# Three plain transfers in place of one with a repeated source, in a conditioned transformer block

## The diff under test

The helper that gave the repeated source of one transfer is replaced by one that issues three transfers of 32 rows each, to the three groups of 32 partitions. The counts that the semaphores are waited for rise accordingly (a transfer adds 16).

```diff
-                def last_rows(w):
-
-                    return w[None, 2 * P:HID].broadcast_to([3, REST, w.shape[1]])
+                def load_last_rows(dst, w, sem):
+                    for r in range(3):
+                        sp.dma_start(dst[r * REST:(r + 1) * REST, :], w[2 * P:HID, :]).then_inc(sem, 16)
...
-                sp.dma_start(wq_raw_c[0:CB, :], last_rows(w_qkv)).then_inc(wqc_in, 16)
+                load_last_rows(wq_raw_c, w_qkv, wqc_in)
...
-                sp.dma_start(wp_raw_c[0:CB, :], last_rows(w_proj)).then_inc(wp_in, 16)
-                sp.dma_start(w1_raw_c[:, :], last_rows(w1)).then_inc(w1_in, 16)
+                load_last_rows(wp_raw_c, w_proj, wp_in)
+                load_last_rows(w1_raw_c, w1, w1_in)
...
-                act.wait_ge(wp_in, 48)
+                act.wait_ge(wp_in, 80)
...
-                act.wait_ge(w1_in, 32)
+                act.wait_ge(w1_in, 64)
...
-                dve.wait_ge(wqc_in, 32)
+                dve.wait_ge(wqc_in, 64)
```

## What the kernel has to compute

```python
mod = jax.nn.swish(c) @ w_mod + b_mod
sh_msa, sc_msa, g_msa, sh_mlp, sc_mlp, g_mlp = jnp.split(mod, 6, axis=1)
xn = _ln(x) * (1 + sc_msa[:, None, :]) + sh_msa[:, None, :]
qkv = xn @ w_qkv + b_qkv
qkv = qkv.reshape(B, N, 3, NH, HD).transpose(2, 0, 3, 1, 4)
q, k, v = (qkv[0], qkv[1], qkv[2])
q = _ln(q, g_q)
k = _ln(k, g_k)
attn = jax.nn.softmax(jnp.einsum('bhqd,bhkd->bhqk', q, k) * HD ** (-0.5), axis=-1)
o = jnp.einsum('bhqk,bhkd->bhqd', attn, v)
o = o.transpose(0, 2, 1, 3).reshape(B, N, H) @ w_proj + b_proj
x = x + g_msa[:, None, :] * o
xn2 = _ln(x) * (1 + sc_mlp[:, None, :]) + sh_mlp[:, None, :]
h = jax.nn.gelu(xn2 @ w1 + b1, approximate=True)
x = x + g_mlp[:, None, :] * (h @ w2 + b2)
```

## Where the time went without the edit

| what | value |
|---|---|
| median of 3 runs | 146.41 us (145.86, 146.41, 147.08) |
| span of the profiled execution, slowest of 8 cores | 144.6 us (139.8 to 144.6 us over the cores) |
| time of that execution by itself | not recorded; the runs above are the times there are |
| TensorE matmul, weight load | 121.3 us (84%), 97.7 us (68%) |
| VectorE, ScalarE, GpSimd | 83.3 us (58%), 73.7 us (51%), 50.0 us (35%) |
| chain that ended last | TensorE 63%, DMA 12%, VectorE 8%, ScalarE 5%, issue 5%, SyncE's queue 3% |
| DMA | 5445 packets, 8.59 MB, mean 59 GB/s |

### One profiled run, no edit

One profiled execution on the slowest core, in us unless ns is written; L12 is line 12 of the kernel. 1 busy time (PEld: TensorE's weight loads), 2 busy tenths in 40 slices (PEclk: granted clock), 3 DMA queues, 4 the chain that ended last, 5 costly groups with the idle time before them and its releaser, 6 DMA issues.

```text
span 144.6 us, 3109 instructions; the slowest of 8 cores (139.8 to 144.6 us)
## 1 busy us (share of the span) xinstructions
PE 121.3 (84%) x1004; PEld 97.7 (68%) x1004; DVE 83.3 (58%) x195; ACT 73.7 (51%) x125; POOL 50.0 (35%) x67
## 2 busy tenths in 40 slices
PE   3906992499779999999789499999889999999990
PEld 3805891389578996657534147545878999989990
DVE  2137039996888668896879865365443665050013
ACT  2100007502924999375679445957947248435530
POOL 3008004921040710599999300001016063443420
PEclk9985699757968999999999879999999999999998
DMA  2799995121069340000000000000000000020002
GB/s 19 120 231 233 174 173 136 72 79 68 0 204 373 129 161 0 7 0 2 0 7 0 0 2 6 1 5 0 0 2 2 5 0 0 5 82 0 0 0 82
DMA packets 5445, 8.59 MB, mean 59 GB/s; under 512 B 1032, under 2 KB 3892, under 8 KB 5431
## 3 DMA queue, kind: packets, MB, share of 16 engines
q1 hardware_dynamic: 4989, 8.38, 22.6%
q10 hardware_dynamic: 442, 0.03, 0.3%
HBM read 7.79 MB, written 0.59 MB: 58 GB/s over the span
## 4 chain that ended last, share of the span: by engine, by line
PE 63%; DMA 12%; DVE 8%; ACT 5%; issue 5%; SPq 3%; DVEq 1%; ACTq 0%
DMA wq_raw<-in_L_cond_w_qkv 12%; PE ps_a L408 5%; PE ps_c L283 4%; PE ps_a L283 4%; PE ps_a L462 3%; PE ps_d L462 3%; PE ps_a L361 2%; DVE max_parts L980 2%; PE ps_b L532 2%; DVE neg_max L965 2%; PE ps_d L532 2%; PE ps_d L539 2%; PE ps_b L533 2%; PE ps_d L510 2%; PE ps_b L539 2%
## 5 line engine op out<-in xcount | busy, mean ns | idle before, releaser
L965 DVE TENSOR_REDUCE neg_max<-ps_a 128x2 f32<-128x512 f32 x32 | 21.4, 687 | 6.0 <-PE ps_a L408 5.2
L1150 POOL TENSOR_TENSOR g_lo<-squares,g_hi 128x256 fp32r<-128x256 f32 x17 | 12.8, 756 | 21.5 <-ACT g_hi L749 21.1
L283 PE MATMUL ps_b<-ident 128*128 128x128 f32 x100 | 15.5, 315 | 2.4 <-POOL ident L1160 2.4
L283 PEld LDWEIGHTS ps_b<-ident 128*128 128x128 f32 x100 | 14.3, 225 | 3.3 <-issue 3.2
L1127 POOL TENSOR_TENSOR rstd<-var_eps,neg_half 128x2 f32<-128x2 f32 x4 | 2.8, 692 | 33.5 <-DVE var_eps L858 33.5
L408 PE MATMUL ps_a<-kT,qT 54*128 54x256 f16 x64 | 11.8, 282 | 2.4 <-DVE neg_max L965 2.2
L1153 POOL TENSOR_TENSOR w_lo<-w_raw,w_hi 128x864 fp32r<-128x864 f32 (+1 forms) x5 | 11.3, 2283 | 0.4 <-POOL wp_c L1204 0.2
L725 ACT ACTIVATE probs<-ps_c,score_scale 128x1024 f32<-128x1024 f32 x8 | 8.9, 1112 | 2.9 <-PE ps_c L448 2.9
L725 ACT ACTIVATE probs<-ps_b,score_scale 128x1024 f32<-128x1024 f32 x8 | 8.9, 1112 | 2.2 <-PE ps_b L448 2.1
L408 PEld LDWEIGHTS ps_a<-kT,qT 54*128 54x128 f16 x64 | 3.9, 96 | 8.6 <-issue 6.7
L356 PE MATMUL ps_a<-wq_hi,t_hi 128*128 128x432 f32 x8 | 3.3, 557 | 6.6 <-ACT wq_hi L769 4.9
(11 more groups left out here) (242 smaller groups left out, 342.1 us busy)
## 6 DMA issues: line engine op xcount, KB each, us to landing
wm<-in_L_cond_w_mod SPq DMA_DIRECT2D x1, 1296.0 KB, 20.8
w_raw<-in_L_cond_w SPq DMA_DIRECT2D x1, 1296.0 KB, 10.6
w_raw<-in_L_cond_w SPq DMA_DIRECT2D x1, 1152.0 KB
wq_raw<-in_L_cond_w_qkv SPq DMA_DIRECT2D x3, 288.0 KB, 18.1
wm<-in_L_cond_w_mod SPq DMA_DIRECT2D x1, 648.0 KB
res<-in_x SPq DMA_DIRECT2D x2, 288.0 KB, 12.9
gates<-gates_scratch SPq DMA_DIRECT2D x2, 288.0 KB, 3.5
out_x<-gated SPq DMA_DIRECT2D x4, 144.0 KB, 1.8
```

Of the source, the lines that this page charges most:

```text
L283: pe.matmul(dst[:, 0:P], ident[:, :], ident[:, :], start=True, stop=True)
L965: dve.tensor_reduce(neg_max[s][:, quad // 2, qt, parity, j:j + 2], ps_a[:, BANK * parity:BANK * (parity + 1)].rearrange("p (j n) -> p j n" ...
L1150: pool.tensor_tensor(g_lo[s][:, m, :], g_full[:, n % G_BUFS, :], g_hi[s][:, m, :].bitcast(F32), ALU.subtract).then_inc(g_lo_kept, 1)
```

## Forecast, written ahead of the run

The arrival of the first weights, loads into `wq_raw` until 24.31 us, was taken to bound the kernel. The terms -4.6 - 1.0 + 0.6 = -5.0 us gave 141.4 us, with a range of 138.6 to 145.0 us.

## Timing with the edit

The kernel now needs 3.3% less time.

| | before | after |
|---|---|---|
| median | 146.18 us (145.86 to 147.08, 4 runs) | 140.85 us (140.84, 140.84, 140.86, 147.79) |
| ratio after to before | | 0.9667, 95% interval 0.9606 to 0.9727 |
| profiled execution: its own time, span of its slowest core | not recorded, 144.6 us | 140.84 us, 139.3 us |
| spans over the eight cores | 139.8 to 144.6 us | 135.3 to 139.3 us |
| chain that ended last | TensorE 63%, DMA 12% (into `wq_raw`) | TensorE 69%, DMA 8% (into `wm`) |

The kernel is 3.3% faster. All eight cores end earlier, by 2.7 to 7.4 us and 4.3 us in the mean; the slowest span falls by 144.6 - 139.3 = 5.3 us. The slowest core is core 5 before and core 7 after, so a difference between these two also holds what differs between cores.

A forecast was written before the change was run, and what follows sets the result against it.

The forecast's parts named there:

- Which load was waited for: At the kernel's start: the chain of waits runs through the loads into `wq_raw` until 24.31 us.
- The bytes of the tail: DMA slices 7 to 9: 0.79 MB moved at one to two tenths busy, close to the three repeated loads' 0.88 MB.
- About three engines: DMA: a transfer with a source repeated three times is put on some three of sixteen engines, 108 KB on each.
- Where the weights were expected: Loads into `wq_raw`: the landing at 24.3 us should come to 15 to 18 us.
- What binds next: After the weights: the first activation, transposed at 17.13 us, binds, and VectorE's `t_full` could follow it.
- the start of `t_full`: VectorE: `t_full` moves from 21.71 to 17.13 us, 4.6 us earlier, nearly all on the chain.
- The 0.6 us taken off for issues and mixing: Whole forecast: 0.6 us of the gain lost to issues and mixing with later loads.
- TensorE's clock: First projection's matmuls at 27.42 us: less idling after warm-up, no slow beginning (1.78 against 1.05 us for four); 1 us gained.
- TensorE busy without a pause from `t_full` on: From `t_full` on: VectorE and TensorE are busy without a pause, so nearly all of the 4.6 us counts.
- The other side: DMA: 32 rows spread no better, two more issues of about half a microsecond delay the rest; 147.3 us; slower by over 1% 0.04.

## Looking back

### Why the prediction was right where it was, and the terms that were mis-sized

**Main cause.** The repeated source of the last rows of `w_qkv` had an outermost dimension of three, and the transfer ran on about three of the sixteen DMA engines. The loads issued behind it, its bias and the even loads of `w_qkv`, ended late with it. VectorE stood idle for 5.79 us, until 20.58 us, for the repeated rows and their bias; with the split it begins on them at 14.29 us. The last of the even loads landed at 24.31 us; with the split it was in by 17.6 us. With the split for `w_qkv` alone the kernel took 141.81 us (ratio 0.9733), with the split for the two later weights alone 145.17 us (1.0013), beside 145.62 us before. One transfer of 96 rows in one run took 140.66 us (0.9717); one of three groups of 32 different rows, 146.41 us (1.0108); both load other rows than the reference wants and serve for their times alone. So neither the number of transfers nor the repeated reading costs the time, but the short outermost dimension. The number of engines is read from shares (0.20 x 16 = 3.2 while 73 GB/s flowed, after the early transfer was in); no row names the engines.

The Trainium skill states this, in "DMA: Bandwidth & Descriptors", section "Rules for kernel authors": an outermost dimension of c below 16, such as a leading broadcast of c copies, confines the whole DMA to at most c engines. The trace agrees, by the 3.2 engines' worth of work and the four times just given.

**Which load was waited for.** The prediction let the kernel wait for the even loads until 24.31 us, as the printed chain does. That chain reaches `t_c` over a wait (L1048) that in VectorE's program stands behind `t_c` and `t_lo`. VectorE's rows show no wait from 20.58 us to the end of `t_lo`, the low part of the modulated activation, at 29.20 us, and the matmuls that need `t_lo` (L361) begin at 29.35 us:

```profile
27.35 1.85 DVE L883 TENSOR_TENSOR t_lo<-t_full,t_hi 128x512 fp32r<-128x512 f32 x1
...
29.35 1.78 PE L361 MATMUL ps_a<-wq_hi,t_lo 128*128 128x432 f32 x4 [0.15 <-DVE t_lo L883]
```

So the wait that came first was that for the repeated rows and their bias, at 20.58 us. On three of the eight cores before (1, 2 and 6), and with the two later weights alone split, the printed chain goes through them too. The even loads were close behind: ScalarE, which waited until 24.31 us for the last of them, then worked on the weights with one pause of 0.17 us. What they would have cost by themselves was not tried. The sum of the prediction went by VectorE's wait in front of the repeated rows, so it did not suffer.

**The bytes of the tail.** The prediction took the 0.79 MB that flowed at one to two tenths from 25.3 to 36.2 us for the three repeated loads, 0.88 MB. The early one cannot be among them, since VectorE read its rows from 20.58 us on; the two later ones are 0.55 MB. With these two split, a tail at a share of 0.18 to 0.21 was still there from 27 to 30 us, made of loads issued behind the early one. About three engines was right; that the two sums of bytes lay close was chance.

**Where the weights were expected.** The prediction had the landing of 24.3 us come to 15 to 18 us. Measured: 17.6 us at the latest on the slowest core. That step held there; the other cores' bounds go up to 18.9 us (core 3).

**What binds next.** The prediction said that the transposes of the first activation would bind `t_full`, the modulated activation, then. They do: `t_full` waits 1.09 us for them, and the chain begins with the weights of the first modulation.

**First mis-sized term: the start of `t_full`.** It was put at 21.71 - 17.13 = 4.6 us earlier; it came 21.71 - 17.96 = 3.75 us earlier. The transposes had been taken as fixed, but on the slowest core they ended at 16.23 + 1.54 = 17.77 us instead of 17.13: the first matmul of the modulation, which waits for its weights, began at 12.85 and not at 12.28 us. Over the eight cores of the changed kernel these weights land between 10.1 and 13.3 us, so this bound shifts from core to core. Each core compared with itself, `t_full` came 0.8 to 4.3 us earlier, 2.7 us in the mean. The 0.6 us taken off for issues and mixing was meant for such losses; it was 0.85 us between the two slowest cores.

**Second mis-sized term: TensorE's clock.** 1 us was expected from matmuls that no longer begin slowly; it was 2.1 us. The first projection, from L361 to the end of its last matmuls, took 29.35 to 36.43 us before, 7.08 us, and takes 25.43 to 30.39 us now, 4.96 us. Its last matmuls before and after:

```profile
35.87 0.56 PE L375 MATMUL ps_b<-wq_c,t_c 98*128 98x432 f32 x2
```

```profile
29.83 0.56 PE L375 MATMUL ps_b<-wq_c,t_c 98*128 98x432 f32 x2
```

The prediction had looked at one slow group of four matmuls, L356 at 1.78 us. Three more followed it (1.78, 1.65 and 1.65 us, now 1.02, 0.95 and 0.94 us), and L356 itself gave nothing, since TensorE now waits 0.85 us for `t_lo` behind it. On the eight cores this stretch took 5.5 to 7.7 us before and takes 4.96 to 4.98 us now. Nor was TensorE busy without a pause from `t_full` on, as the prediction also said: before, it stood idle for 4.92 us in front of L356, and the granted clock was 0.50 (the level of 1.2 GHz) from 28 to 32 us. Now the warm-up runs up to L356 and the clock is 1.00 (2.4 GHz) from 20 to 32 us. On the slowest cores of the other kernels it was alike: 0.50 for a while behind idle times of 5.02 us (the two later weights alone split) and 3.49 us (three groups of 32 different rows), and 1.00 there where that idle time was 0.15 us or nothing (`w_qkv` alone split, 96 rows in one run). So the shorter projection goes with the clock. That the idle time is what cost the clock is not shown: in front of the matmuls of the first modulation TensorE stood idle for 5.36 us before and for 5.83 us now, and the clock from 12 to 16 us was 0.50 before and is 1.00 now.

**The sum on the chain.** 3.75 us at `t_full`, 0.17 us more up to L361 (7.64 us between the two before, 7.47 us now) and 2.12 us in the first projection make 6.04 us; 0.72 us are given back from there to the matmuls at 42.99 us (48.31 us before; 11.88 us between them before, 12.60 us now), 0.39 us of it as a wait of TensorE for VectorE's work on the second activation, which before was done in time. That leaves 5.32 us, and the span fell by 5.3 us, so between these two cores the rest of the kernel took as long as before. Forecast were -5.0 us and 141.4 us; the median is 140.85 us. That the forecast came so close is in part luck: the start of `t_full` fell short by 0.85 us, the clock gave 1.1 us more than was put on it, and 0.72 us were given back, for which the forecast had no term. The mean over the cores, each compared with itself, is 4.3 us.

**The other side.** That 32 rows would spread no better, and that two more issues would delay all that follows, was held against it, with 147.3 us. The delay came, and larger: the first load into `wq_raw` was issued 2.9 us later, at 6.94 us. It did no harm, as nothing on the chain waits for these loads any more: VectorE first reads them at 18.87 us, without a wait.

### What to carry to other kernels

Look at DMA share and GB/s together: here a stretch at a share of 0.2 that still moved 70 to 80 GB/s was a few engines working alone, and the transfer behind it had a short outermost dimension, as a repeat or as a stride. It can lie further back in the queue than the stretch, as the loads behind it end late too. Put a long dimension outermost, or issue one transfer per repeat; it pays where loads that are waited for stand behind it in the queue (3.3% here), and pays nothing measurable where they don't (1.0013). Before counting on the whole of an earlier landing, find what the waiting engine would wait for next, and remember that this bound moves too. Take the wait from the engine's own rows as well as from the printed chain.

### What was not expected of the hardware

The three short issues held SyncE's queue for 3.93 us together (0.46 us at the least and 2.24 us at the most; 2.5 to 3.9 us over the eight cores), where the one transfer with the repeated source had held it for 0.94 us. With `w_qkv` alone split they held it for 5.30 us. It is not the number of issues alone: with the one transfer of 96 rows, the following two loads into `wq_raw` held the queue for 3.78 us, and with the three groups of 32 rows the small bias load behind them held it for 3.13 us. In each case the queue stood somewhere between 2.5 and 8 us after the start, with the first large loads just issued. Later issues went the other way: the load of the two full tiles of `w_proj` held the queue for 4.59 us before and for 0.88 us now, and the last of the early loads was issued by 19.9 us before and by 13.8 us now. What the queue waits for in these stretches was not tried.
